# First half's logits and choice ahead of the second half's rows, with the weighing of rows on ScalarE

## The edit

In the first FFN the second half's inputs get only their statistics before the first half's maximum, choice and scores; the scale and the rows of the second half follow behind. TensorE transposes two quads and forms their logits, then the ranks and one product of the shared expert, then the other two quads. The rows are weighed with the scores on ScalarE, tile by tile, and no longer on VectorE for these two phases (the second FFN keeps it there), and GpSimd waits for a new semaphore of it. VectorE's first product of the shared expert moves behind the second half's choice, and the PSUM banks of the shared expert's two columns of work are exchanged.

```diff
@@ -286,6 +286,8 @@
         logits_ready = sem("logits_ready")
         top_ready = sem("top_ready")
         escore_ready = sem("escore_ready")
+        score_ready = sem("score_ready")
+        rows_weighed = sem("rows_weighed")
         onehot_ready = sem("onehot_ready")
         ranks_ready = sem("ranks_ready")
         eid_ready = sem("eid_ready")
@@ -348,7 +350,7 @@
 
         part_stores = lambda i: 1 if i // 2 % 2 else 3
 
-        sh_bank = lambda n, c, part: bank[(((0, 1), (5, 6)), ((5, 7), (6, 4)))[n][c][part]]
+        sh_bank = lambda n, c, part: bank[(((5, 6), (0, 1)), ((5, 7), (6, 4)))[n][c][part]]
         shy_bank = lambda n, q: (bank[7], bank[0])[n] if q < SH_AHEAD[n] else bank[q]
         eid_row_at = (bank[3][0:1, 2 * P:3 * P], bank[3][0:1, 2 * P:3 * P])
 
@@ -533,6 +535,8 @@
                 for t in range(TILES):
                     if t % 4 == 0:
                         pool.wait_ge(slots_ready, n * QUADS + t // 4 + 1)
+                        if n == 0:
+                            pool.wait_ge(rows_weighed, t // 8 + 1)
                     nc.gpsimd.indirect_dma_start(
                         rows_dram[n], bass.IndirectOffsetOnAxis(slot_i[:, t:t + 1].bitcast(U32), 0),
                         xn[:, t, :], None).then_inc(scattered, 16)
@@ -634,6 +638,12 @@
                 act.wait_ge(top_ready, k + 1)
                 nc.scalar.activation(escore[:, first:last], top[:, first:last], ACT.Exp, scale=-1.0).then_inc(escore_ready, 1)
 
+            def weigh_rows(k):
+                act.wait_ge(score_ready, k + 1)
+                for t in range(*TILES_OF[k]):
+                    ins = nc.scalar.activation(xn_tile(t), xn_tile(t), ACT.Copy, scale=score[:, t:t + 1])
+                ins.then_inc(rows_weighed, 1)
+
             def sh_silu(n, i):
                 act.wait_ge(shg_ps, 8 * n + i + 1)
                 at_least(act, shh_sb, 8 * n + i - 1)
@@ -646,16 +656,20 @@
             def ffn(n):
                 if n == 0:
                     transposed(0, 0, 2)
+                    score_exp(0)
+                    weigh_rows(0)
                     transposed(0, 2, 4)
-                    score_exp(0)
                     score_exp(1)
+                    sh_silu(0, 0)
+                    sh_silu(0, 1)
+                    weigh_rows(1)
                 else:
                     for i in range(3):
                         sh_silu(1, i)
                     transposed(2, QUADS - 1)
                     sh_silu(1, 3)
                     score_exp(3)
-                for i in range(4 * n, 2 * SH_AHEAD[n]):
+                for i in range(2 * n + 2, 2 * SH_AHEAD[n]):
                     sh_silu(n, i)
 
                 base = n * TURNS
@@ -849,9 +863,15 @@
                     after(ins)
                     statistics(first, last)
                 else:
-                    for g in range(first, last):
-                        dve.wait_ge(x_loaded[g], 16)
-                        statistics(g, g + 1)
+                    input_statistics(first, last)
+                scaled_rows(first, last)
+
+            def input_statistics(first, last):
+                for g in range(first, last):
+                    dve.wait_ge(x_loaded[g], 16)
+                    statistics(g, g + 1)
+
+            def scaled_rows(first, last):
                 inverse_std(first, last)
 
                 tiles = slice(4 * first, 4 * last)
@@ -899,13 +919,22 @@
                 tiles = slice(*TILES_OF[k])
                 dve.wait_ge(escore_ready, k + 1)
                 after(nc.vector.tensor_scalar(escore[:, tiles], escore[:, tiles], 1.0, None, ALU.add))
-                after(nc.vector.reciprocal(score[:, tiles], escore[:, tiles]))
+                ins = nc.vector.reciprocal(score[:, tiles], escore[:, tiles])
+                if k < 2:
+                    ins.then_inc(score_ready, 1)
+                else:
+                    after(ins)
 
             def weigh_rows(k):
 
                 first, last = TILES_OF[k]
                 x = xn[:, first:last, 0:P]
                 after(nc.vector.tensor_tensor(x, x, score[:, first:last].unsqueeze(2).broadcast_to([P, last - first, P]), ALU.mult))
+                first_slots(k)
+
+            def first_slots(k):
+
+                first, last = TILES_OF[k]
                 after(nc.vector.tensor_scalar(first_slot[:, first:last], rtop[:, first:last], float(-PAGE), float(SLOTS),
                                               ALU.mult, ALU.add))
 
@@ -966,25 +995,26 @@
                 dve.wait_ge(consts_ready, 2)
                 if n == 0:
                     normalize(0, 0, 2)
-                    normalize(0, 2, 4)
+                    input_statistics(2, 4)
                     tops(0)
                     choose(0)
                     chances(0)
-                    weigh_rows(0)
-                    tops(1)
+                    scaled_rows(2, 4)
+                    first_slots(0)
                     spare_pages(0)
                     place_quad(0, 0)
                     place_quad(0, 1)
-                    sh_product(0, 0)
+                    tops(1)
                     used_pages()
                     choose(1)
                     chances(1)
-                    weigh_rows(1)
-                    sh_product(0, 1)
+                    first_slots(1)
+                    sh_product(0, 0)
                     more_pages(1)
                     place_quad(1, 2)
+                    sh_product(0, 1)
+                    place_quad(1, 3)
                     sh_product(0, 2)
-                    place_quad(1, 3)
                     sh_product(0, 3)
                 else:
                     last = QUADS - 1
@@ -1271,14 +1301,17 @@
                     nc.tensor.matmul(eid_row_at[n], eid[:, :], identf[:, :], start=True, stop=True).then_inc(eid_row, 1)
 
                 if n == 0:
-                    for g in range(QUADS):
-                        at_least(pe, xnT_ready, g - 1)
-                        transpose_rows(0, g, bank[g % 2])
-                        if g:
-                            logits(0, g - 1)
-                    logits(0, QUADS - 1)
+                    def rows_and_logits(first, last):
+                        for g in range(first, last):
+                            at_least(pe, xnT_ready, g - 1)
+                            transpose_rows(0, g, bank[g % 2])
+                        for g in range(first, last):
+                            logits(0, g)
+
+                    rows_and_logits(0, 2)
                     ranks(0)
                     sh_up(n, 0)
+                    rows_and_logits(2, 4)
                     ranks_behind(1)
                     sh_up(n, 1)
                     ranks(1)
```

## The computation

```python
x = layernorm(hidden).reshape(-1, 128)                       # 2048 tokens
shared = (silu(x @ shared_gate) * (x @ shared_up)) @ shared_down   # inner width 256
logits = x @ gate_w                                          # 32 experts
e = argmax(logits); score = sigmoid(max(logits))
routed = expert_ffn[e](x * score)                            # one expert of 32 for each token
out = hidden + 0.5 * (shared + routed)
```

## Baseline

| | before |
|---|---|
| median of 3 runs | 635.89 us |
| profiled execution, its own time | 637.31 us |
| profiled span | 635.6 us |
| PE busy | 551.2 us (87%) |
| DVE (VectorE) busy | 466.8 us (73%) |
| ACT (ScalarE) busy | 381.8 us (60%) |
| POOL (GpSimd) busy | 149.3 us (23%) |
| L536, issues of the scatter, both FFNs | 32.0 us busy in 32 |

### One profiled run, no edit

One profiled execution on the slowest core, in us unless ns is written; L12 is line 12 of the kernel. 1 busy time (PEld: TensorE's weight loads), 2 busy tenths in 40 slices (PEclk: granted clock), 3 DMA queues, 4 the chain that ended last, 5 costly groups with the idle time before them and its releaser, 6 DMA issues.

```text
span 635.6 us, 13810 instructions
## 1 busy us (share of the span) xinstructions
PE 551.2 (87%) x4594; PEld 217.9 (34%) x4594; DVE 466.8 (73%) x871; ACT 381.8 (60%) x815; POOL 149.3 (23%) x238
## 2 busy tenths in 40 slices
PE   2875999955588999999999999999999985799991
PEld 2642444433231222222222222222224444534440
DVE  6771444446579899999999999999996584534442
ACT  2310344313513899999999999999997742134440
POOL 2176344515410000000000000000000043214552
PEclk9995999987755999999999999999999997989996
DMA  8994222122341000101001010000000000111114
GB/s 271 350 362 150 77 83 86 53 76 90 102 156 50 2 3 1 52 2 37 19 2 52 2 52 3 2 2 2 3 2 2 3 26 27 31 40 54 50 41 142
DMA packets 39280, 40.70 MB, mean 64 GB/s; under 512 B 5193, under 2 KB 33502, under 8 KB 39216
## 3 DMA queue, kind: packets, MB, share of 16 engines
q1 hardware_dynamic: 36144, 35.58, 17.8%
q0 software_dynamic: 3072, 4.28, 2.0%
HBM read 26.85 MB, written 14.88 MB: 66 GB/s over the span
## 4 chain that ended last, share of the span: by engine, by line
PE 69%; DVE 10%; DMA 6%; issue 5%; POOL 3%; ACT 3%; another core or an unknown queue 1%; SPq 1%; POOLq 0%; ACTq 0%; DVEq 0%
PE bank L1472 22%; PE pair L1449 18%; PE pair L1333 7%; PE bank L1350 5%; DVE rowmax L1088 4%; DMA xe<-rows 4%; PE pair L1342 3%; POOL rows L536 2%; PE bank L1244 2%; ACT oT L777 2%; PE bank L1461 1%; PE bank L1482 1%; PE bank L1321 1%; PE bank L1401 1%; PE pair L1172 1%
## 5 line engine op out<-in xcount | busy, mean ns | idle before, releaser
L1088 DVE TENSOR_REDUCE rowmax<-pair 128x1 f32<-128x1024 f32 x256 | 294.5, 1218 | 14.3 <-PE pair L1449 14.3
L764 ACT ACTIVATE arena<-bank 128x512 f32<-128x512 f32 x500 | 271.1, 597 | 30.2 <-PE bank L1461 23.1
L1449 PE MATMUL pair<-k_stack,q_stack 48*128 48x512 bf16 x512 | 163.0, 404 | 10.8 <-DVE rowmax L1088 9.8
L1472 PE MATMUL bank<-arena 128*32 128x256 f32 x2048 | 160.9, 392 | 3.0 <-ACT oT L777 0.7
L1461 PE MATMUL bank<-q_stack,k_stack 51*128 51x512 bf16 x500 | 152.1, 386 | 0.4 <-ACT arena L764 0.4
L1034 DVE TENSOR_TENSOR arena<-pair,arena 128x256 f32<-128x256 f32 x64 | 39.6, 619 | 74.4 <-ACT arena L671 60.9
L545 POOL DMA_INDIRECT y<-yb,slot_token x64 | 62.9, 983 | 87.1 <-ACT yb L676 65.0
L1472 PEld LDWEIGHTS bank<-arena 128*32 128x32 f32 x2048 | 43.4, 108 | 98.5 <-issue 63.5
L1333 PE MATMUL pair<-w_exp,xeT 128*64 x128 | 69.0, 622 | 0.4 <-ACT xeT L666 0.4
L1335 PE MATMUL pair<-w_exp,xeT 128*64 128x512 f32 x128 | 68.9, 621 | 0.0
L1449 PEld LDWEIGHTS pair<-k_stack,q_stack 48*128 48x128 bf16 x512 | 28.4, 95 | 117.4 <-DVE rowmax L1088 84.1
(11 more groups left out here) (196 smaller groups left out, 601.1 us busy)
## 6 DMA issues: line engine op xcount, KB each, us to landing
xe<-rows SPq DMA_DIRECT2D x64, 66.0 KB
w_exp<-in_r_gate SPq DMA_DIRECT2D x4, 1024.0 KB
w_exp<-in_r_up SPq DMA_DIRECT2D x4, 1024.0 KB
w_exp<-in_r_down SPq DMA_DIRECT2D x4, 1024.0 KB
rows<-q_stack SPq DMA_DIRECT2D x1, 2112.0 KB, 8.6
rows<-empty_row SPq DMA_DIRECT2D x32, 66.0 KB
q_stack<-y SPq DMA_DIRECT2D x8, 256.0 KB, 3.4
q_parts<-arena SPq DMA_DIRECT2D x12, 128.0 KB, 2.1
```

What stands on the lines that cost most here:

```text
L764: nc.scalar.activation(prob[c % 2 * GH + head_of(u, c, k)], ring_bank("score", STEPS * u + i), ACT.Exp, scale=SCALE).then_inc(prob_ready, 1)
L1088: nc.vector.tensor_reduce(rowmax[u % 2][:, m:m + 1], pair[j % 2][:, :], AX_X, ALU.max).then_inc(smax_read, 1)
L1449: ins = nc.tensor.matmul(pair[j % 2][:, part * BANK:(part + 1) * BANK], q_stack[r][rows, half, l, t * P:(t + 1) * P], k_stack[r][rows, l, ...
L1472: ins = nc.tensor.matmul(bank[6][32 * h:32 * (h + 1), cols], v_grp[u % 2][:, c, h, :], prob[c % 2 * GH + h][:, cols], start=(c == 0 and w ...
```

## A guess before measuring

The prediction took the first FFN's serial path of slots, scatter and page loads as the bound. Of a scatter ending 3 to 4.5 us earlier it counted 3.3 us, attention unchanged: 632.6 us, range 626.0 to 638.5 us.

## On the chip

The kernel needs nearly the same time, 0.32% less.

| | before | after |
|---|---|---|
| median of 22 runs each | 636.0 us | 633.47 us |
| ratio, with its 95% interval | | 0.9968 [0.9956, 0.9979] |
| profiled span | 635.6 us | 633.2 us |
| end of the scatter's last issue, first FFN | 49.37 us | 46.08 us |
| first transposition of a page (turns start) | 58.03 us | 58.08 us |

The scatter ends 3.29 us earlier, and the turns start at the same time. The gain is made in the first eight turns (74.24 - 72.08 = 2.16 us), nearly all of it by the third transposition of a page (62.02 - 59.90 = 2.12 us), and stays about that size to the end.

The account below looks back on a forecast made before the run.

Parts of the forecast that it names:

- The maximum of the first half's logits: First FFN, VectorE: with the new order the maximum comes at about 14 us instead of 19.48 us.
- The 9.5 us counted from there to the first slots: First FFN: about 5.4 us for choice and slots plus about 4.1 us for the second half's scale and rows.
- The slots and the scatter: First FFN: first slots at 23.6 us, some 3.6 us earlier; GpSimd's scatter ends 3 to 4.5 us earlier.
- the issue that took 2.00 us: First FFN's scatter on GpSimd: this issue goes along with VectorE's weighing of 1.23 us; 0.96 us otherwise.
- ScalarE's weighings of a half: First FFN: ScalarE's sixteen smaller weighings should fit beside the scatter, the second eight only just.
- the load of 5.14 us: First FFN: taken as the first load of a page, behind a landing of 5.37 us with its issue.
- The start of the turns: First FFN, TensorE's turns over the expert pages: wait for scattered rows loaded back; 3.3 us counted as gain.
- VectorE's idle stretch: First FFN: idle up to 51.64 us, 2.3 us behind the end of the scatter's last issue; expected to move with it.
- ScalarE's idle stretch in the second FFN: Idle of 7.11 us on the chain of waits; may move or drop if it depends on where instructions lie.
- way to 626 us: Second FFN: sixteen more instructions ahead move or drop ScalarE's 7.11 us idle, giving down to 626 us.
- way to 640 us: ScalarE's idle moves ahead of the shared expert's activations and costs some 7 us more, about 640 us.

## Looking back

### Why the prediction was right in time and wrong in its path

The time was forecast at 632.6 us, and 633.47 us was measured; the direction and nearly the size were right. The path was not: the forecast had the turns over the expert pages start 3.3 us earlier, and they started when they did before. That an earlier scatter of the rows paid in another place, and by nearly as much, was luck.

**Main cause.** The kernel gained 2.0 us by the ratio (0.0032 x 636) and 2.5 us by the medians, because the first pages were in when TensorE's turns over the expert pages began, so the turns filled without waiting for them, and at a higher granted clock. The turns themselves began at 58.08 us instead of 58.03. From the first to the ninth transposition of a page it took 16.2 us before and 14.0 us after. Of these 2.2 us, 1.23 us is the first product's earlier start (60.12 to 58.89 us), and 0.89 us the first pair of products at 2.4 instead of 1.2 GHz (61.02 + 1.06 - 60.12 = 1.96 us before, 59.37 + 0.59 - 58.89 = 1.07 us after). The pages held the turns again in a run in which GpSimd stopped its scatter after eight of the sixteen issues until the first of the shared expert's outputs had been added to the residual: there the turns began at 59.16 us, the first to the ninth took 16.1 us, and no gain clear of the noise was left (ratio 0.9989 [0.9964, 1.0013]). All seven traces agree: the first to the ninth took 13.6 to 14.4 us in the three where two pages were in as the turns began, 15.2 and 15.3 us where TensorE stood 0.29 and 0.69 us for the second page, and 16.1 and 16.2 us where it stood 1.21 us. How far the clock alone would have carried the gain was not run.

**One trace is not the median.** In the trace of a kernel with the same first FFN (GpSimd held back only in the second) the turns began at 59.66 us and the ninth transposition came at 74.09 us, against 74.24 us before. So the first FFN's program alone does not fix its gain; the 2.0 to 2.5 us come from 22 runs each, and the steps above from one trace each.

**The maximum of the first half's logits.** The forecast took these logits to be complete at 13.87 us in the kernel before, and the maximum at about 14 us with the new order. That was a misread row: its eight records were the four fp32 matmuls of one quad, two records each, and a half has two quads. The maximum came at 15.67 us. The 9.5 us counted from there to the first slots were right (9.28 us, to 24.95 us).

**The slots and the scatter.** The forecast had the slots 3.6 us and the scatter's end 3 to 4.5 us earlier. The slots came only 2.3 us earlier, because of the misread row. The scatter's end moved by 3.29 us all the same, since the issue that took 2.00 us beside VectorE's weighing took 0.96 us, as forecast. ScalarE's weighings of a half took 2.45 us and held no issue. Also misread, without weight for the sum: the load of 5.14 us taken for a page's first was the second of four.

**The start of the turns.** The forecast let VectorE's idle stretch move with the scatter and counted 3.3 us for the turns. This is the step that failed. The turns also wait for three sums of the shared expert, VectorE's additions of a quad's output to the residual, each behind a down product of TensorE. The stretch did end earlier (47.12 instead of 51.64 us), but it now stood ahead of the first sum instead of the second, and two of ScalarE's activations were held with it. Behind it two down products of 3.8 us each and two sums were left, so the third sum ended at 57.06 us, as it had before (56.95 us). Both products ran at a granted clock of 0.50; at 1.00 the second one of the kernel before took 2.05 us. The prediction had followed the chain of waits through the scatter and the pages, and not priced the second gate beside it. Before, with the 1.0 us that TensorE needs from there to its first transposition (57.07 to 58.08 us after) the third sum would have let the turns start at 57.96 us, while the pages did so at 58.03 us. That the shared expert held them after the change is shown by a run: with the third quad's products moved from in front of the turns to behind them, the turns started at 55.19 us, and waited for pages then.

**What the idle stretches are.** TensorE's matmuls were long done by the profile, and the signals (semaphore updates) by which it says so arrived late, beside GpSimd's issues of the scatter. In the changed kernel the first down product ended at 40.05 us, TensorE's records go on behind it with other products until 43.79 us, and the sum began at 47.12 us. With GpSimd held silent after eight issues the first sum began at 40.28 us, 0.18 us behind its down product, with the DMA engines nearly as full (357 against 366 GB/s); with GpSimd held in the same way in the second FFN instead, the copy that followed its transposes by 6.1 us followed them by 0.7 us, and the kernel took 630.34 us against 637.09 us of before. The Trainium skill, Perfetto Trace Analysis, Tensor Engine Instruction (MATMUL, LD_WEIGHTS), says that a matmul's end in a profile is computed from its size and the SBUF delay, and that its signal is sent when PSUM has acknowledged the bytes. In the second FFN's trace 6.06 us lay between the recorded end and the copy that the signal released; what in the scatter delays the signal, and why other signals beside it are in time, was not shown.

**ScalarE's idle stretch in the second FFN.** The forecast's way to 626 us was that this stretch moves or drops with where the instructions lie. It did not: 7.11 us before, 7.01 us after, with sixteen more instructions ahead; with the scatter held it was 1.63 us. It goes with the scatter, not with the program's length. The way to 640 us was that such a stretch moves ahead of the shared expert's activations. One did stand there in the first FFN after the change (10.87 us of ScalarE), but it ran beside VectorE's wait, and the third sum ended within 0.11 us of where it had.

**What the two parts are worth.** The forecast put the gain into an earlier scatter, whatever makes it earlier. With the weighing on ScalarE alone the scatter ended 1.1 us earlier and the kernel gained nothing (ratio 1.0012), since the late signals came at 51.0 us with two down products left, where the kernel before had one, and the turns started at 61.95 us. With the new order alone the ratio was 0.9975 [0.9956, 0.9995], against 0.9968 [0.9956, 0.9979] for both: the order is the larger part of the gain, and whether it is all of it stays open.

### What to carry to other kernels

Where two gates end within a microsecond of each other, moving one is worth only what the other leaves: follow both back before a sum is made, and ask what work still lies behind each wait. When an engine idles for a signal of TensorE whose matmuls are long done, look at what GpSimd is issuing; holding a long run of indirect DMAs for a few us can be worth more than starting it earlier (here 630.34 us in the second FFN), unless what the DMAs carry is then late itself, as in the first FFN (636.62 us). A gain can also come without an earlier start, if the data for the first iterations is already there.

### What the hardware showed that was not expected

- Signals of TensorE came late beside a run of indirect DMA issues on GpSimd: the second down product of the shared expert in the kernel before ended at 45.75 us by its records (43.70 + 2.05), and the addition of its output began at 51.64 us; the copy behind the last transposes of the second FFN waited 6.1 us. The length varies: with the same program in the first FFN, the first such addition began at 47.12 us in the changed kernel and at 48.74 us in the one with GpSimd held only in the second FFN. Where GpSimd was not held, the late signals came 0.97 to 2.76 us behind the end of the last issue of their run (2.27 us before, 1.04 us after the change on VectorE). Whether signals of other engines are ever held in this way was not tested.
- In the run with GpSimd held in the first FFN a signal that was 1.62 us late came at 50.34 us while the issues ran on until 51.57 us, so the end of the issues is not needed to release it; and the signal before it, at 45.86 us, was in time beside the issues.
- An fp32 matmul of this kernel leaves two records, a transposition one: the sixteen records of the first half's logits (11.97 us, 3.60 us long) are eight matmuls, the eight of its transpositions eight.
- An issue of the scatter beside VectorE's weighing of 128x1024 took 2.00 us in the kernel before, but 1.18 and 1.28 us in the kernel with the new order alone; most others took 0.96 us. The 2.00 us and the 1.28 us were issues that began during the weighing, 0.07 and 0.79 us behind its start, and both ended 0.84 us behind its end (33.36 and 31.98 us); the one of 1.18 us had begun 0.70 us ahead of it.
